# A four-layer attention and expert kernel: value times output weights ahead of time, attention in single steps, late factors

**Trace summary.** How to read it: one execution, slowest core, us unless ns; L and a number is a source line. 1 busy time by engine, 2 the same in 40 slices (tenths; PEclk the granted TensorE clock), 3 DMA queues, 4 the chain that set the end, 5 groups by cost and what they waited for, 6 DMA issues and landing times.

```text
span 198.8 us, 3600 instructions; the slowest of 8 cores (194.1 to 198.8 us)
## 1 busy us (share of the span) xinstructions
PE 167.7 (84%) x1292; PEld 144.7 (73%) x1292; DVE 106.9 (54%) x342; ACT 110.5 (56%) x334; POOL 41.1 (21%) x77
## 2 busy tenths in 40 slices
PE   2986999689959999999846869799838859999995
PEld 2976758567748999999625757578534639999994
DVE  2257977885587135421655553686686942323112
ACT  3244766785596446676521503964257676486760
POOL 1220020332034021000233020346142732200000
PEclk9999999999995799999965587999966699999999
DMA  6899999996000000000000000000000000000000
GB/s 135 203 373 363 319 317 350 354 350 251 30 0 3 0 3 3 0 0 3 0 0 0 2 3 0 0 2 3 0 0 0 3 0 0 3 2 0 3 0 26
DMA packets 2753, 15.43 MB, mean 78 GB/s; under 512 B 432, under 2 KB 1200, under 8 KB 1840
## 3 DMA queue, kind: packets, MB, share of 16 engines
q1 hardware_dynamic: 2592, 15.01, 23.5%
q10 hardware_dynamic: 144, 0.20, 0.3%
HBM read 15.07 MB, written 0.13 MB: 76 GB/s over the span
## 4 chain that ended last, share of the span: by engine, by line
PE 67%; DVE 11%; DMA 6%; POOL 5%; issue 4%; ACT 4%; SPq 1%; DVEq 0%; POOLq 0%
PE psum L476 16%; PE psum L462 15%; DMA l_w<-in_l 6%; PE psum L849 3%; PE psum L1212 2%; PE psum L1191 2%; POOL ebuf L1518 2%; PE psum L1544 2%; PE psum L1352 2%; PE psum L857 2%; PE psum L735 2%; PE psum L841 2%; PE psum L720 1%; PE psum L835 1%; PE psum L1167 1%
## 5 line engine op out<-in xcount | busy, mean ns | idle before, releaser
L536 ACT ACTIVATE ebuf<-psum,small 128x128 f32<-128x128 f32 x144 | 40.3, 377 | 15.9 <-PE psum L462 15.9
L476 PE MATMUL psum<-f_w,ebuf 128*128 128x128 f32 x288 | 38.5, 280 | 2.1 <-ACT cwT L522 1.2
L462 PE MATMUL psum<-xnT,f_w 128*128 128x128 f32 x288 | 38.9, 283 | 0.0
L476 PEld LDWEIGHTS psum<-f_w,ebuf 128*128 128x128 f32 x288 | 35.3, 194 | 3.7 <-issue 2.4
L462 PEld LDWEIGHTS psum<-xnT,f_w 128*128 128x128 f32 x288 | 35.5, 196 | 0.8 <-issue 0.7
L248 POOL TENSOR_TENSOR rstd<-ve,mhalf 128x1 f32<-128x1 f32 x18 | 9.9, 554 | 61.9 <-DVE ve L236 48.1
L549 DVE SCALAR_TENSOR_TENSOR small<-psum,cw,small 128x128 f32<-128x128 f32 x32 | 11.0, 350 | 17.1 <-PE psum L476 16.3
L549 DVE SCALAR_TENSOR_TENSOR moe<-psum,cw,moe 128x128 f32<-128x128 f32 x16 | 5.4, 349 | 11.5 <-PE psum L476 11.3
L260 PE MATMUL psum<-small,xn 128*128 128x128 f32 x14 | 4.9, 352 | 7.5 <-DVE xn L243 7.3
L260 PEld LDWEIGHTS psum<-small,xn 128*128 128x128 f32 x14 | 2.3, 163 | 10.8 <-DVE xn L243 10.3
L1518 POOL TENSOR_TENSOR ebuf<-ebuf,rr 128x512 f32<-128x512 f32 x8 | 8.3, 1042 | 7.6 <-DVE rr L1473 7.6
(11 more groups left out here) (226 smaller groups left out, 339.0 us busy)
## 6 DMA issues: line engine op xcount, KB each, us to landing
f_w<-in_f SPq DMA_DIRECT2D x4, 2048.0 KB, 32.2
l_w<-in_l SPq DMA_DIRECT2D x4, 512.0 KB, 13.1
small<-in_small SPq DMA_DIRECT2D x1, 1458.5 KB, 17.1
f_w<-in_f SPq DMA_DIRECT2D x1, 1024.0 KB, 11.9
l_w<-in_l SPq DMA_DIRECT2D x1, 1024.0 KB, 18.9
rows<-in_rows SPq DMA_DIRECT2D x1, 320.0 KB, 13.2
small<-in_small SPq DMA_DIRECT2D x1, 216.0 KB, 6.7
small<-in_small ACTq DMA_DIRECT2D x1, 192.0 KB, 3.1
```

The source lines that it names most:

```text
L462: ins = pe.matmul(s.hidden(k), s.w1(k // M.fc, k % M.fc), tok(xnT, s.t), start=True, stop=True)
L476: ins = pe.matmul(s.y_at(e), s.h_at(e, c), s.w2(e, c), start=(c == 0), stop=(c == M.fc - 1))
L536: act.activation(s.h_at(k // M.fc, k % M.fc), s.hidden(k), M.func, bias=W(M.b1)[:, k:k + 1]).then_inc(hT_ready[t], 1)
```

**Starting point.**

| what | value |
|---|---|
| time, median of 3 | 199.44 us (199.03 to 199.66) |
| profiled execution: its own time; span of its slowest core | 200.57 us; 198.8 us |
| cores' spans | 194.1 to 198.8 us |
| busy share: TensorE, VectorE, ScalarE, GpSimd | 84%, 54%, 56%, 21% |
| mean granted TensorE clock, core 2 | 0.914 |
| chain that ended last: TensorE, VectorE, DMA, GpSimd, ScalarE | 67%, 11%, 6%, 5%, 4% |

**Task.**

```python
# L1 attention: 16 heads of 64, context as keys and values
Q, K, V = proj(x_n, Wq, bq), proj(ctx, Wk, bk), proj(ctx, Wv, bv)
attn = softmax(Q @ K.T / sqrt(64))                 # per head, 128 x 77
x = x + concat_heads(attn @ V) @ Wo.T
# L1 ffn: 8 experts, top 2, width 512, then a layernorm
# L2 attention: one head; L2 ffn: gelu(x_n @ U1 @ V1 + b1) @ U2 @ V2 + b2
# L3 attention: 8 heads of 64, keys = layernorm(ctx) (77, masked) and gated latents (128)
kv = concat(layernorm(ctx), layernorm(x_n) * gate)
x = x + concat_heads(softmax(q @ k.T, masked) @ v) @ Wout
# L3 ffn: self-attention, 16 heads of 8 (128 keys), then 8 experts, top 1, width 512
```

**Change tried.**

- Ahead of time, the 16-head values of the context are computed transposed (v1T, bias added) and multiplied per head by that head's output weights into `vo` (77 x 128 per head). The attention then adds up the 16 products of weights and `vo` in one accumulation; the copies of weighted values, the output projection and the constant const1 with its addition go.
- U1 V1, U2 V2, the 8-head keys and values of the context and constS leave stream "b" for a stage Factors of stream "c", which starts once tile 0 has finished its second mixture (`y_used[0] >= 2 * E`) and uses tile 0's banks.
- The 8-head attention goes in four quarters of two heads.
- In the three many-head attentions, the second part of the steps (exponential sums, copies of turned weights, weighing, projection) is a Late stream of its own, "e" or "f", so that ORDER places each step by itself. All four ORDER strings are new.
- In the last attention the scale 8^-0.5 moves into the head mask, which takes one small VectorE operation from two of four quarters, and two of the four copies of turned weights go from ScalarE to VectorE.

```diff
 ORDER = {
-    "pe": ("cacbacbccaccaccabcaacaacacabcccaccbabaabbbabbaabbbbbabbbbaababbabbababababbabbabaaababbabbabbbbabbba"
...
+    "pe": ("ccabdacbcacaccccacbacccacbacacacbaccacabaababbbabebbbabbbabeaebebffabaabfafaaabaabbabbabdbbbabbabbab"
...
+        early = sb("early", [P, 2 * T * C3 * P])
+        qT, v3l = [[early[:, (i * T + t) * 512:(i * T + t + 1) * 512] for t in range(T)] for i in range(2)]
+        v1T = early[:, 0:C1 * NK]
...
+        class Late(Stage):
+            def __init__(s, stage):
+                s.pe, s.act, s.dve = stage.late_pe, stage.late_act, stage.late_dve
+
+            def pool(s, pool, order):
+                yield from ()
...
                 if M is M0 and t == 1:
-                    pe.wait_ge(v1a_ready, 2)
-                    pe.wait_ge(v1d_ready, 2)
-                    pe.wait_ge(const1_ready, 1)
+                    pe.wait_ge(voa_ready, 4)
+                    pe.wait_ge(vod_ready, 4)
...
+            def rows_pe(s, pe, first, r):
+                c0, c1 = K1_ROUNDS[r]
+                for c in range(c0, c1):
+                    at = (first + c) * P
+                    ins = pe.matmul(s.b[r][:, (c - c0) * NK:(c - c0 + 1) * NK], l1_w[:, at:at + P], ctxT[:, :],
+                                    start=True, stop=True)
+                ins.then_inc(k1_psum, 1)
...
+            def out_pe(s, pe, g):
+                for j in range(4):
+                    c = g % 2 * 4 + j
+                    at, v = (3 * C1 + c) * P, c * NK + g // 2 * KC
+                    for half in range(2):
+                        p = slice(half * D1, (half + 1) * D1)
+                        ins = pe.matmul(s.b[(2 * g + half) % 3][0:KC, j * P:(j + 1) * P],
+                                        v1T[p, v:v + KC], l1_w[p, at:at + P], start=True, stop=True)
+                ins.then_inc(k1_psum, 1)
...
+                pe.wait_ge(in_l1v, 16)
+                pe.wait_ge(k1d_ready, 1)
+                s.rows_pe(pe, 2 * C1, 0)
+                yield
...
-                pe.wait_ge(in_l1v, 16)
-                for j in range(2 * T):
...
-                    at = 2 * C1 * P + (j % 2) * 512
-                    pe.matmul(s.b[j % 3][0:KC, :], keys(ctxT, j // 2), l1_w[:, at:at + 512],
-                              start=True, stop=True).then_inc(v1_psum, 1)
-                    yield
...
                 pe.wait_ge(in_l1o, 16)
-                pe.wait_ge(in_second, 16)
-                pe.wait_ge(v1d_ready, 1)
-                for c in range(C1):
-                    at = (3 * C1 + c) * P
-                    ins = pe.matmul(s.b[1][:, 0:P], W("l1_bv")[:, c:c + 1].to_broadcast((P, P)), l1_w[:, at:at + P],
-                                    start=(c == 0), stop=(c == C1 - 1))
-                ins.then_inc(v1_psum, 1)
+                pe.wait_ge(a1d_ready, 2)
+                pe.wait_ge(a1a_ready, 3)
+                s.out_pe(pe, 0)
+                yield
...
+                act.wait_ge(k1_psum, 5)
+                s.biased_act(act, v1T, "l1_bv")
                 yield
...
-                for j in (0, 2):
-                    act.wait_ge(v1_psum, j + 1)
-                    act.copy(v1[:, j * 512:(j + 1) * 512], s.b[j % 3][0:KC, :]).then_inc(v1a_ready, 1)
...
-                act.wait_ge(v1_psum, 5)
-                act.copy(const1[:, :], s.b[1][:, 0:P]).then_inc(const1_ready, 1)
-                yield
+                for g in range(4):
+                    act.wait_ge(k1_psum, 9 + g + 1)
+                    dst, src = s.vo_at(g, 0)
+                    act.copy(dst, src).then_inc(voa_ready, 1)
+                    yield
...
-            def weigh_pe(s, pe, half):
-                pe.wait_ge(L1.pt_ready[s.t], L1.u0 + 2 * half + 2)
-                for j in range(8):
-                    h = 8 * half + j
-                    at = (s.t * H1 + h) * D1
-                    ins = pe.matmul(s.b[2 * half][j % 2 * D1:(j % 2 + 1) * D1, j // 2 * P:(j // 2 + 1) * P], v1[:, at:at + D1],
-                                    s.pT[0:KC, h * P:(h + 1) * P], start=True, stop=True)
-                ins.then_inc(L1.o_psum[s.t], 1)
-
-            def project_pe(s, pe, half):
-                pe.wait_ge(L1.o_ready[s.t], L1.h0 + half + 1)
-                for c in range(4 * half, 4 * half + 4):
-                    at = (3 * C1 + c) * P
-                    ins = pe.matmul(s.projected, s.oT[:, c * P:(c + 1) * P], l1_w[:, at:at + P],
-                                    start=(c == 0), stop=(c == C1 - 1))
-                if half == 1:
+            def weigh_pe(s, pe, u):
+                pe.wait_ge(L1.pt_ready[s.t], L1.ta0 + u + 1)
+                for h in range(4 * u, 4 * u + 4):
+                    ins = pe.matmul(s.projected, s.pT[0:KC, h * P:(h + 1) * P], vo[s.t][:, h * P:(h + 1) * P],
+                                    start=(h == 0), stop=(h == H1 - 1))
+                if u == 3:
                     ins.then_inc(L1.w_psum[s.t], 1)
...
                 if t == 1:
-                    pe.wait_ge(k3c_ready, 2)
+                    pe.wait_ge(l2_ready, 2)
+                    pe.wait_ge(v2_ready, 1)
...
-                if t == 1:
-                    pe.wait_ge(constS_ready, 1)
-                    pe.wait_ge(v3c_ready, T)
...
-                    s.turn_pe(pe, 2 * half + 1)
-                    yield
-                    if half:
-                        s.project_pe(pe, 0)
-                        yield
-                    s.weigh_pe(pe, half)
-                    yield
-                s.project_pe(pe, 1)
-                yield
+                for u in range(4):
+                    s.turn_pe(pe, u)
+                    yield
...
+            def late_pe(s, pe):
+                pe.wait_ge(voa_ready, 4)
+                pe.wait_ge(vod_ready, 4)
+                for u in range(4):
+                    s.weigh_pe(pe, u)
+                    yield
 
             def exps_act(s, act, u):
...
+            def late_dve(s, dve, ch):
+                t = s.t
+                for u in range(4):
+                    s.sums_dve(dve, ch, u)
+                    yield
+                finish_heads(dve, ch, L1, 2, t, s.projected, tok(x_res, t), 0)
                 yield
 
...
-                pool.wait_ge(const1_ready, 1)
-                pool.wait_ge(xn_ready[t], 3)
-                pool.tensor_tensor(tok(x_res, t), tok(x_res, t), const1[:, :], ALU.add).then_inc(added[t], 1)
-                yield
...
+        class Factors(Stage):
+
+
+
+            b = side[0][0:3]
+
+            def pe(s, pe):
+                b0, b1, b2 = s.b
+                pe.wait_ge(u1_ready, 1)
+                pe.wait_ge(y_used[0], 2 * E)
+                pe.matmul(b0[:, :], W("f2_u1"), W("f2_v1"), start=True, stop=True).then_inc(uv_psum, 1)
+                yield
+                for c in range(FC):
+                    ins = pe.matmul(b1[:, c * P:(c + 1) * P], W("f2_u2")[:, c * P:(c + 1) * P], W("f2_v2"),
+                                    start=True, stop=True)
+                ins.then_inc(uv_psum, 1)
+                yield
+                pe.wait_ge(cn_ready, T)
+                for t in range(T):
+                    ins = pe.transpose(b2[:, t * KC:(t + 1) * KC], tok(ctxn, t), ident[0:KC, 0:KC])
+                ins.then_inc(cnT_psum, 1)
+                yield
+                pe.wait_ge(in_l3, 16)
+                pe.wait_ge(cnT_ready, 1)
+                pe.wait_ge(uv1_ready, 1)
+                for c in range(3):
+                    at = (C3 + c) * P
+                    ins = pe.matmul(b0[:, c * NK:(c + 1) * NK], l3_w[:, at:at + P], ctxnT[:, :], start=True, stop=True)
+                ins.then_inc(k3c_psum, 1)
+                yield
+                pe.wait_ge(uv2_ready, 1)
+                at = (C3 + 3) * P
+                pe.matmul(b1[:, 0:NK], l3_w[:, at:at + P], ctxnT[:, :], start=True, stop=True).then_inc(k3c_psum, 1)
+                yield
+                pe.matmul(b2[0:KC, :], keys(ctxnT, 0), l3_w[:, 2 * C3 * P:3 * C3 * P], start=True, stop=True).then_inc(k3c_psum, 1)
+                yield
+                pe.wait_ge(k3c_ready, 1)
+                pe.matmul(b0[0:KC, :], keys(ctxnT, 1), l3_w[:, 2 * C3 * P:3 * C3 * P], start=True, stop=True).then_inc(k3c_psum, 1)
+                yield
+                pe.wait_ge(k3c_ready, 2)
+                for u in range(QS):
+                    ins = pe.matmul(b1[:, 0:P], W("s_bv")[:, u:u + 1].to_broadcast((P, P)), W("s_wo")[:, u * P:(u + 1) * P],
+                                    start=(u == 0), stop=(u == QS - 1))
+                ins.then_inc(k3c_psum, 1)
+                yield
+
...
+            def dve(s, dve, ch):
+                b0, b1, b2 = s.b
...
+                dve.tensor_scalar(u1, u1, sum3[:, :], None, ALU.subtract).then_inc(u1_ready, 1)
+                yield
...
-            def e_at(s, u, m):
-                at = u * 1024 + m * K3
+            def e_at(s, u, j):
+                at = u * 512 + j * K3
                 return s.e[:, at:at + K3]
...
```

(202 more changed lines are left out.)

339 lines of the change are left out of this document (145 added, 194 removed).

**Outcome.** Run time went down by 5.1%.

| | before | after |
|---|---|---|
| time, median of 4 | 199.24 us (198.86 to 199.66) | 188.82 us (187.95 to 191.88) |
| ratio, 95% interval | | 0.9492 (0.9442 to 0.9542) |
| span of the slowest core, profiled execution | 198.8 us | 187.1 us |
| median of the cores' spans | 194.9 us | 185.4 us |
| mean granted TensorE clock, slowest core | 0.914 | 0.973 |

The kernel is 10.4 us (5.2%) faster.

The account below looks back on a forecast made before the run. The prediction took TensorE as the limit where the change acts first. Its terms, +0.9 - 0.5 - 3.5 - 1.5 = -4.6 us, gave 194.8 us, range 190.0 to 199.5.

Parts of the forecast that it names:

- early work: Ahead of the attention: new value and output-weight products take 6.2 us against about 5.3 for the old, so +0.9 us.
- the factors: Factors and 8-head keys and values, 5.6 us, move behind tile one's mixture where TensorE idles; 3.5 us credited at half clock.
- weighing and projection: 16-head attention, per tile: weighing plus output projection goes from 3.8 us to 3.6, -0.5 us in all.
- one window: From 42 to 57 us, where the change acts first: TensorE busy 14.14 of 15 us, taken as the limit.
- a round trip left out of each chain: 16-head attention: a copy and a round trip leave each chain; no size given.
- The danger that four product groups on three banks wait for copies: Early work: four product groups share three banks, each waits for copies, tile two's first mixture for the last, +4 us.
- slow case: Early bank waits, +4 us, with moved factors landing at half clock in the chain: 202 us; chance of slower 0.16.
- Quarters and free placement: 8-head attention in quarters with freer placement: 1.5 us gained over 122 to 165, extra small VectorE operations eating part.
- one halved scaling step: 8-head attention: quarters halve the first reciprocal-to-scaling step, 1.56 us on GpSimd.

**Why the direction was right and the size wrong.**

The prediction forecast 194.8 us (190.0 to 199.5), a gain of 4.6; the kernel took 188.8 us, a gain of 10.4.

**Main cause.** TensorE has less to do in a stretch where it is nearly full, and a wait of 2.2 us in that stretch, with the fall of the clock behind it, is gone. The stretch goes from the end of tile 1's first mixture to the end of both second mixtures: 58.7 us before and 47.7 after on the slowest core, 11.0 less, while its whole span shrank by 11.7. On a core whose clock was at full rate in both kernels TensorE had 6.8 us less to do there and 0.9 us less idle time; on the slowest core of before a fall of the clock to 0.52 of full rate cost 3.2 us more, and no core of the kernel after shows one there. Two experiments show both parts. Products as many and as wide as the moved ones, put back there with nobody reading them, brought the time to 194.0 us, 5.2 more. Putting only three TensorE steps behind a layernorm wait in place of ahead of it, with the same work, brought it to 195.2 us, 6.4 more. The last two attentions as before brought it to 192.7 us, 3.9 more. These losses are 15.5 us, and 12.7 with the 2.8 us taken off that the early work cost, against a gain of 10.4: they lean on each other and cannot simply be added.

**The shortfall of the forecast**, on the slowest cores: in the full stretch it had 4.0 us (3.5 for the factors, 0.5 for weighing and projection) and 11.0 were gained, by 6.8 of TensorE work, 0.9 of idle time and 3.2 of clock. Ahead of it, it had a loss of 0.9 and 2.8 were lost; in the last two attentions it had 1.5 and 3.8 were gained. Two steps failed most: the factors were credited with too little, and a wait in the full stretch with the clock behind it was no term of the sum.

Point by point:

- *The factors, credited with 3.5 us of 5.6 since some would not fit at a half clock.* This step failed. The 5.6 was right in size (unread products of their number and width brought 5.4 us of TensorE's busy time and 5.2 us of time), and where the factors went no loss shows: the idle stretch that received them did not stay at its clock. From the end of the second mixtures to the end of the low-rank part the granted clock on core 0 was 0.58 before and 0.91 after, and the stretch shrank from 19.6 to 18.4 us with the work added. A discount for a low clock must ask what the added work does to the clock. Yet the clock there is worth little by itself: in a run with the factors put back early and unread products where they had gone, the clock rose from 0.65 to 0.91 against the same run without these products, and the stretch fell by 0.6 us; what is left sets its pace by waits. What the discount feared can happen with another order: with the move alone, made on the kernel before, the full stretch became 3.6 us shorter on a core at full clock, the receiving one 3.1 us longer, and the time was 199.0 us, ratio 0.9992 (0.9966 to 1.0018). That order also kept the wait of the next point.
- *A wait and a clock fall in the full stretch were not in the sum.* This step failed too, and it is the larger one: the prediction took the stretch as full by one window (14.14 of 15 us busy, up to 57 us, where most of this wait still lay ahead) and read the clock only where it was low and TensorE idle. In the kernel before TensorE waits 2.2 us for a layernorm near 56 us, and cores 2, 5 and 6 show a lowered clock in the 10 us behind it while TensorE is busy all the time: this costs full price, and the time is that of the slowest core. In 37 further undisturbed executions of the kernel before, cores with a mean clock of 0.914 had spans of 197.3 to 198.9 us, those with 0.947 of 193.0 to 194.4, and the slowest core never had more than 0.931. The new order has tile 1's transposition and weighing steps ready to fill that wait, 0.3 us after. With three of them behind the wait it is 2.6 us again, the clock is at 0.50 from 57 us, and 6.4 us are lost: about 2.2 of idle and 3.0 of slower products on core 0. The Trainium skill, page "TensorE: Matmul & The Clock Gate", section "HAM oscillation", describes a kernel whose waits between bursts throttle the clock, so that each burst starts at half rate. This trace agrees in that the clock fell to 0.50 behind a wait of 2.6 us; only on core 6 did it fall within the wait, while core 0 first ran products at full clock for about 0.6 us, and core 2 of the kernel before for about 1.8.
- *Weighing and projection, -0.5 us, and a round trip left out of each chain.* The products were sized well (0.89 us for four, 3.6 per tile). The round trips were named and given no price. With values and weights kept apart only one undisturbed execution was had, 194.8 us, with a clock fall of its own, so their size stays open.
- *Early work, +0.9 us.* This term was too small: the slowest core reached the end of tile 1's first mixture 2.8 us later. The value product took 2.36 us (2.1 forecast) and paired products 1.08 to 1.11 us for eight (1.02 forecast), about 0.5 us more in all. TensorE waited 1.4 us in all for ScalarE's copies of their results. And the value product, 7 us earlier than before, waited 0.9 us for the transfer of its weights, which no term had (0.5 to 1.8 us on four cores, the four slowest). How much of the 2.8 each carries was not isolated. The danger that four product groups on three banks wait for copies, which the prediction kept for its slow case, came true in part and was outweighed. With values and weights apart that mixture ended 1.8 us earlier, by medians over the cores.
- *Quarters and free placement, -1.5 us.* This term was too small as well: measured 3.9 us (2.2 to 5.7), 3.4 in the stretch itself. Equal TensorE work, 41.0 us busy in both, ran in 48.8 us in place of 52.2: the sum priced only one halved scaling step (1.56 us on GpSimd, 0.88 after), while TensorE idles 7.8 us in place of 11.2 over the whole stretch. Whether quarters or order does it was not tried.

What stays open: what the product with the output weights is worth by itself, and how the gain in the last two attentions divides between quarters and order. The orders of the runs were made by hand, and the runs with the factors early, with the move alone and with values and weights apart had waits of their own.

**What to carry to other kernels.**

Price a wait by what stands behind it. A TensorE wait ahead of a stretch that is full of products can cost more in clock than in idle time, and it is paid on the slowest core; fill it with ready steps of the other tile. The same low clock in a stretch bound by round trips costs almost nothing, and work added there can come free. And when a change takes work out of a full stretch and also reorders it, add the parts up only after asking what becomes the limit once one is gone: here the move alone, in the order made for it, gave nothing.

**What the hardware showed that was not expected.**

- One wait of 2.6 us (on core 0 from 53.0 to 55.5 without any product) in an otherwise busy stretch went with a clock near 0.50 on all eight cores, for about 7 us and on one core for about 10, while TensorE, the wait aside, was busy all the time. A wait of 2.2 us in the kernel before was followed by one on three of eight cores, with two of them near 0.51 from 60 to 65 us.
- A lowered clock had very different prices: 3.0 us in the stretch full of products (0.94 against 1.00 over 53 us), and 0.6 us where round trips set the pace (0.65 against 0.91 over 19 us).
- Products on 64 rows that share the array in pairs took 0.135 us each at 128 columns, against 0.22 for full ones. The Trainium skill, page "TensorE: Matmul & The Clock Gate", Part 3 on packing small matmuls, says that matmuls on separate parts of the array can run at the same time; this trace agrees, with 0.27 us for a pair where two full ones take 0.44.
